# Two output tensors with alternating expert tiles, and four transfers started at other points of a convolution-attention-experts kernel

## The chip, the cores and the metric

The kernel runs on one core of a Trainium2 chip. The time is that of one execution of the whole program on the device, in microseconds; lower is better. Each kernel is run several times and the median counts.

## What is computed

The input `x` is two images of 256 channels by 64 x 64 points. One convolution-like layer with sampled attention, one linear attention layer and one mixture of experts follow each other. The change touches the last two. Cut to what matters, the reference for the experts is:

```python
xf = x.reshape(-1, 256)                        # 8192 tokens, normalised over the channels
probs = softmax(xf @ gate_w + gate_b)          # 8 experts
top2_vals, top2_idx = top_k(probs, 2)
cw = zeros((N, 8)).at[arange(N)[:, None], top2_idx].add(top2_vals)
for w1, b1, w2, b2, we in experts:             # each token goes to two experts
    acc += we[:, None] * (gelu(xf @ w1 + b1) @ w2 + b2)
```

The result is added to the layer's input. The attention layer forms, per head and token, a gated running sum of outer products of keys and values and multiplies the queries by it; for the change it matters only that it goes over the tokens in 16 turns in order, each with one chunk of `x` of 128 x 1024 numbers (512 KB).

## The kernel before, in words

The program is a row of phases, each a block with one instruction stream per engine; a barrier stands between two blocks. The order within an engine is the order in which the code is written, and semaphores hold an engine until another has come far enough. The convolution's phases (`conv_layer`) take about the first 1846 us and are not touched. `attn_phase` and `ffn_phase` follow.

**Attention** (`attn_phase`, from line 960). SyncE (`sp`) waits until VectorE and GpSimd have cleared eight buffers (line 1080), then loads 16 constants (line 1082), 16 small blocks into the cleared buffers `s_blk` and `wg_blk` (lines 1085 and 1086), then chunk 0 of x in the first call of `turn` (line 1091). All engines wait for the 32 constants. `schedule` (line 1057) calls `turn(t, p, a, b, c)` for t from -1 to 16: part `a` prepares chunk t+1, part `b` works on chunk t, part `c` finishes chunk t-1. Turn -1 has only `a`, turn 0 has `a` and `b`. In each turn SyncE loads the chunk that is prepared one turn later, loads x again for the residual (line 1094) and stores the finished chunk (line 1096). ScalarE begins the phase with one DMA that has nothing to do with attention (line 1343): it writes an empty row into each of the 18176 rows of `slots` in DRAM, 18.8 MB. An empty row has weight zero and names one of 128 spare output rows. The semaphore `cleared` tells GpSimd in the expert phase that it has landed.

**Experts** (`ffn_phase`, from line 1634). ScalarE starts the loads of all weights into `all_w` (lines 1848 and 1849, 9.3 MB) and SyncE those of nine constants (lines 1722 and 1723, `names` last). The tokens are two segments of 8 units of 512 tokens. For each unit TensorE turns the chunk (line 1783) and multiplies it with the gate weights (line 1788), ScalarE copies the tokens out (`tok`, line 1860) and takes a root (`std`, line 1862), VectorE normalises, and SyncE stores the tokens into `out` (line 1731), which is the residual. After the last unit of a segment `route(s)` on VectorE computes for each token which two slots it goes to; slots are grouped by expert in tiles of 128 rows, 71 tiles per segment. GpSimd then deals: 2 x 32 indirect DMAs per segment write the rows (256 values, 8 weights, a token number) to `slots` (line 1751 for segment 0; for segment 1 line 1756, two of them ahead of each of the first 32 tiles).

**The tile stage** takes the 142 tiles in order. For tile i: SyncE loads its rows into one of five buffers `xt` (line 1740), which waits until the scatter of tile i-5 has landed, and for tiles 0 and 71 until all deals of the segment have. TensorE turns it (line 1809, `flip`), multiplies with the first weights (line 1820) and the second (line 1830); it turns tile i+2 and does the first layer of tile i+1 before the second layer of tile i. ScalarE does the copies and Gelu. VectorE copies the weights of the tile's expert (`bring`, line 2030, 128 x 2316) and gives the result `res` (line 2045), one of three buffers. GpSimd adds the result to the output by an indirect DMA with addition (line 1764):

```python
pool.wait_ge(dve_y.sem, dve_y.upto(0, f"res{i}"))
if i:
    pool.wait_ge(added, 16 * i)
```

The second wait keeps two scatters from touching the same token at once: a token of a segment has two experts and so stands in two tiles, and an addition that reads a row which another has yet to write would lose one of them. Tiles of different segments never share a token, but the spare rows are shared, and there is one count `added`.

Of the kernel before, what the change touches and what calls it, by code (L numbers as in the profile page):

```python
# [12 lines left out]
P = 128  # L13
# [946 lines left out]
def attn_phase(nc, x_dram, out_dram, slots, empty_rows, cleared, wq, wk, wv, wo, qb, kb, vb, ob, gate_weight, gate_bias, kv_scale, qk_scale,  # L960
# [4 lines left out]
    with ExitStack() as ctx:  # L965
# [376 lines left out]
        def _(act):  # L1342
            act.dma_start(slots.rearrange("(n p) w -> p n w", p=P), empty_rows.unsqueeze(1).to_broadcast([P, TILES, ROW])).then_inc(cleared, 16)
# [6 lines left out]
            def turn(t, p, a=True, b=True, c=True):  # L1350
# [73 lines left out]
                for i in range(STEPS):  # L1424
# [10 lines left out]
                    if a:  # L1435
                        side(i)
            schedule(act, turn)
# [190 lines left out]
SPARE = BATCH * TOKENS  # L1628
# [5 lines left out]
def ffn_phase(nc, x_dram, out_dram, slots, cleared, experts, gate_w, gate_b, ones_mean, ones, before, identity, ramp, restart, names):  # L1634
# [3 lines left out]
    with ExitStack() as ctx:  # L1638
# [75 lines left out]
        added = sem("added")  # L1714
# [5 lines left out]
        def _(sp):  # L1720
            for dst, src in consts:
                sp.dma_start(dst[:], src).then_inc(ready, 16)
            sp.dma_start(names_sb[:], names.bitcast(I32)).then_inc(ready, 16)
            for u in range(units):
# [3 lines left out]
                if u >= 1:  # L1728
                    sp.wait_ge(act_t.sem, act_t.upto(0, f"tok{u - 1}"))
                    mine = out_dram[(u - 1) * CHUNK:u * CHUNK].rearrange("(b p) w -> p b w", p=P)  # L1730
                    sp.dma_start(mine, x_tok[(u - 1) % 3][:]).then_inc(tok_stores[(u - 1) % 3], 16)
            sp.wait_ge(act_t.sem, act_t.upto(0, f"tok{units - 1}"))
            mine = out_dram[(units - 1) * CHUNK:units * CHUNK].rearrange("(b p) w -> p b w", p=P)
            sp.dma_start(mine, x_tok[(units - 1) % 3][:]).then_inc(tok_stores[(units - 1) % 3], 16)
            for i in range(TILES):
                if i % SEG_TILES == 0:
                    sp.wait_ge(dealt[i // SEG_TILES], 16 * 2 * NB)
                if i >= 5:
                    sp.wait_ge(added, 16 * (i - 4))
                sp.dma_start(xt[i % 5][:], slots[i * P:(i + 1) * P]).then_inc(xt_loads[i % 5], 16)  # L1740

        @block.gpsimd
        def _(pool):
# [9 lines left out]
            for i in range(TILES):  # L1753
                if i < NB:
                    for c in range(2):
                        pool.indirect_dma_start(slots, bass.IndirectOffsetOnAxis(index[1][:, c, i:i + 1], 0),  # L1756
                                                rows[1][:, i], None).then_inc(dealt[1], 16)
                if i == 0:
                    for k in range(3):
                        pool.wait_ge(tok_stores[k], 16 * len(range(k, units, 3)))  # L1760
                pool.wait_ge(dve_y.sem, dve_y.upto(0, f"res{i}"))
                if i:
                    pool.wait_ge(added, 16 * i)
                pool.indirect_dma_start(out_dram, bass.IndirectOffsetOnAxis(xt[i % 5][:, ID_AT:ID_AT + 1].bitcast(I32), 0),  # L1764
                                        res[i % 3][:], None, compute_op=ALU.add).then_inc(added, 16)
            pool.wait_ge(added, 16 * TILES)
# [78 lines left out]
        def _(act):  # L1845
            for tr in (act_t, act_route, act_xT, act_hid):
                tr.credit(act)
            act.dma_start(all_w[:, 0:E // 2], experts[:, 0:E // 2]).then_inc(weights, 16)
            act.dma_start(all_w[:, E // 2:], experts[:, E // 2:]).then_inc(weights, 16)

# [4 lines left out]
            for u in range(units):  # L1855
# [7 lines left out]
                if u == SEG_UNITS - 1:  # L1863
                    exponent(0)
            exponent(1)
# [23 lines left out]
        def _(v):  # L1889
# [135 lines left out]
            def bring(i):  # L2025
                e = v.value_load(owner[0:1, i:i + 1], min_val=0, max_val=E - 1)
# [5 lines left out]
            def give(i):  # L2032
# [10 lines left out]
                if i >= 3:  # L2043
                    v.wait_ge(added, 16 * (i - 2))
# [41 lines left out]
def ununits(rows):  # L2086
    return np.ascontiguousarray(rows[:SPARE].reshape(UNITS, BATCH, UNIT, WIDTH).transpose(1, 3, 0, 2).reshape(BATCH, 256, 64, 64))
# [97 lines left out]
```

## Time and profile before

| | |
|---|---|
| median of 3 runs | 4003.81 us (3985.74, 4003.81, 4007.34) |
| the profiled execution, its own time | 3996.56 us |
| its span from first to last instruction | 3994.8 us |
| TensorE, weight loads, VectorE, ScalarE, GpSimd busy | 82%, 65%, 63%, 44%, 47% |
| mean granted TensorE clock | 0.908 of full |

The busy shares are means over very different phases. The slices of the page show where an engine is the limit and where all of them wait; the chain of waits tells what released the work that ended last; the timeline gives the single instructions.

### The profile page before, as it was taken

The numbers are of one execution on the slowest core, as the hardware profiler recorded it, in microseconds if no ns is written. First come the engines' busy times: TensorE is split into PE (matmuls) and PEld (weight loads), VectorE is DVE, ScalarE is ACT, GpSimd is POOL, SyncE is SP. The second block draws the span as 40 slices with busy tenths as digits, with TensorE's granted clock in tenths as the row PEclk, the third lists the DMA queues.
The fourth block names the chain that finished last, engine by engine and source line by source line (L and its number), as shares of the span: only waits on it lengthen the run. The fifth ranks groups of instructions, "written<-read, shape, count | busy, mean of one in ns | idle before, by whom it ended". The sixth has DMA issues, their size and how long they took to land. (4 is left out here: it accounts for less than half of the span.)

```text
span 3994.8 us, 109680 instructions
## 1 busy us (share of the span) xinstructions
PE 3280.0 (82%) x44204; PEld 2597.1 (65%) x44204; DVE 2508.3 (63%) x4181; ACT 1751.4 (44%) x2837; POOL 1889.3 (47%) x816
## 2 busy tenths in 40 slices
PE   4699999995799999992888888888887547788887
PEld 2399999992499999990444444444444546677776
DVE  5566767663566767662576877876878454445454
ACT  3566666663566666661333333333332112233332
POOL 6466766660266667661233333333333068633333
PEclk9899999998899999996889888888888559999999
DMA  5254444446344444449600000000000544433333
GB/s 190 80 118 89 107 103 97 105 97 223 89 98 99 98 107 98 98 97 237 125 17 33 17 23 28 17 22 29 17 23 17 211 160 99 88 56 57 56 58 49
DMA packets 138740, 342.77 MB, mean 86 GB/s; under 512 B 26096, under 2 KB 92016, under 8 KB 120304
## 3 DMA queue, kind: packets, MB, share of 16 engines
q1 hardware_dynamic: 90272, 257.02, 25.1%
q0 software_dynamic: 29472, 49.63, 6.3%
q10 hardware_dynamic: 18480, 28.75, 3.1%
q8 instruction: 383, 6.28, 0.7%
q14 instruction: 133, 1.09, 0.1%
HBM read 191.28 MB, written 94.11 MB: 71 GB/s over the span
## 5 line engine op out<-in xcount | busy, mean ns | idle before, releaser
L1136 POOL TENSOR_TENSOR at_pair<-at_q,at_v 128x1024 f32<-128x1024 f32 (+15 forms) x256 | 355.6, 1392 | 703.8 <-PE at_paired L1306 703.7
L633 POOL TENSOR_SCALAR sa_hy<-sa_hy 128x2048 f32<-128x2048 f32 x66 | 502.1, 7607 | 380.3 <-ACT sa_hy L733 380.3
L663 PE MATMUL sa_out<-sa_A,cl_v_table 128*128 128x128 f32 x4224 | 526.6, 281 | 7.1 <-issue 4.4
L710 PE MATMUL sa_pairs<-sa_hx_own,sa_ahy 128*64 128x128 f32 x8192 | 499.9, 275 | 4.6 <-issue 2.5
L663 PEld LDWEIGHTS sa_out<-sa_A,cl_v_table 128*128 128x128 f32 x4224 | 490.1, 193 | 20.3 <-issue 3.9
L836 DVE COPY sa_A<-sa_pairs 128x1024 f32<-128x1024 f32 x256 | 313.4, 1224 | 268.1 <-PE sa_pairs L710 268.1
L710 PEld LDWEIGHTS sa_pairs<-sa_hx_own,sa_ahy 128*64 128x64 f32 x8192 | 445.0, 138 | 5.1 <-issue 5.0
L1764 POOL DMA_INDIRECT out<-ffn_res,ffn_xt x142 | 238.5, 1680 | 368.4 <-DMA out<-ffn_res,ffn_xt 292.5
L721 ACT COPY sa_scores<-sa_singles 128x512 f32<-128x512 f32 x528 | 281.3, 586 | 217.8 <-PE sa_singles L657 217.8
L630 POOL TENSOR_TENSOR sa_hx<-cl_ramp,cl_where 128x2048 f32<-128x2048 f32 x66 | 240.9, 3651 | 247.4 <-POOLq L239 180.1
L682 PE MATMUL sa_singles<-sa_scores,sa_hy_t 128*64 128x64 f32 x8192 | 287.5, 228 | 53.0 <-ACT sa_hy_t L740 44.4
L682 PEld LDWEIGHTS sa_singles<-sa_scores,sa_hy_t 128*64 128x64 f32 x8192 | 266.6, 142 | 70.5 <-issue 44.9
L1820 PE MATMUL ffn_turned<-ffn_xT,ffn_first_rows 128*128 128x128 f32 x2272 | 290.2, 283 | 0.1
L1820 PEld LDWEIGHTS ffn_turned<-ffn_xT,ffn_first_rows 128*128 128x128 f32 x2272 | 277.3, 199 | 0.5 <-DVE ffn_first_rows L2030 0.5
L1599 DVE TENSOR_TENSOR at_weighed<-at_gk,at_paired 128x64 f32<-128x64 f32 (+14 forms) x240 | 165.6, 690 | 178.3 <-PE at_paired L1306 174.1
L1830 PE MATMUL ffn_turned<-ffn_first_rows,ffn_hidden 128*128 128x256 f32 x1136 | 273.5, 385 | 0.0
L740 ACT ACTIVATE sa_hy_t<-sa_wy 64x2048 f32<-64x2048 f32 x132 | 252.1, 1910 | 21.0 <-DVE sa_hx_own L791 12.3
L1603 DVE TENSOR_TENSOR at_acc<-at_acc,at_weighed 128x64 f32<-128x64 f32 (+14 forms) x240 | 254.1, 1059 | 8.2
L1306 PE MATMUL at_paired<-at_pair,at_s_blk 64*64 64x256 f32 (+15 forms) x4096 | 207.3, 321 | 62.1 <-DVE at_weighed L1599 36.2
L1878 ACT ACTIVATE ffn_hidden<-ffn_turned,ffn_first_rows 128x128 f32<-128x128 f32 x568 | 162.0, 368 | 213.3 <-PE ffn_turned L1820 213.3
L2030 DVE COPY ffn_first_rows<-ffn_all_w 128x2316 f32 x142 | 196.1, 1382 | 88.8 <-issue 88.4
L808 DVE TENSOR_TENSOR sa_ahy<-sa_hx,sa_singles 128x512 f32<-128x512 f32 x256 | 174.7, 683 | 104.5 <-PE sa_singles L682 104.2
(311 smaller groups left out, 5880.6 us busy)
## 6 DMA issues: line engine op xcount, KB each, us to landing
sa_wy<-rows_y SPq DMA_DIRECT2D x136, 512.0 KB, 6.3
sa_hx_own<-sa_hx SPq DMA_DIRECT2D x264, 256.0 KB, 4.6
slots<-in_c_empty ACTq DMA_DIRECT2D x1, 18815.0 KB, 110.6
ffn_xt<-slots SPq DMA_DIRECT2D x142, 132.5 KB, 2.1
ffn_all_w<-in_f_experts ACTq DMA_DIRECT2D x2, 4632.0 KB, 18.9
gn_x<-in_x_in SPq DMA_DIRECT2D x8, 1024.0 KB, 9.2
pr_x<-in_x_in SPq DMA_DIRECT2D x16, 512.0 KB, 4.4
base<-pr_base SPq DMA_DIRECT2D x16, 512.0 KB, 2.9
```

The source lines that it names most:

```text
L630: return nc.gpsimd.tensor_tensor(buf, grid, places, ALU.subtract)
L633: return nc.gpsimd.tensor_scalar(buf, buf, 1.0, 1.0, ALU.min, ALU.subtract)
L663: mm = nc.tensor.matmul(out_ps[:, 0:P], v_table[:, x], A[:, x], start=(x == 0), stop=(x == HS - 1), skip_group_check=True)
L682: mm = nc.tensor.matmul(singles[64 * h:64 * h + 64, k % 3, j * 64:j * 64 + 64], hy_t[:, p, a, h].rearrange("q r n -> q (r n)"), scores[:, ...
L710: mm = nc.tensor.matmul(pairs[64 * h:64 * h + 64, k % 2, j * P:(j + 1) * P], ahy[:, a], hx_own[:, :, a * SIDE + h * HS:a * SIDE + h * HS + ...
L721: return copy(scores[:, :, k * G8:k * G8 + G8], singles[:, (4 + k) % 3].rearrange("q (x n) -> q n x", n=64))
L740: return nc.scalar.activation(hy_t[mine, p, :, :, r], wy[mine], ACT.Relu, bias=1.0, scale=-1.0)
L836: nc.vector.tensor_copy(A[:, :, k * 32:(k + 1) * 32], pairs[:, k % 2].rearrange("q (n x) -> q x n", x=HS)).then_inc(dve_t.done(f"a{k}"), 1)
L1136: nc.gpsimd.tensor_tensor(dst, q_part, v_part, ALU.mult).then_inc(pool_b.done(f"pair{i}"), 1)
L1603: nc.vector.tensor_tensor(mine, mine, weighed[:].rearrange("p h g n -> p (h g) n")[:, :, 0:GROUP - far], ALU.add).then_inc(dve_b.done(f"ad ...
L1820: mm = nc.tensor.matmul(hid_ps[i % 2][:, m], w_buf[i % 3][:, at:at + P], xT[i % 2][:, k], start=(k == 0), stop=(k == H - 1))
L1830: mm = nc.tensor.matmul(y_ps[i % 2], hidden[i % 2][:, m], w_buf[i % 3][:, at:at + WIDTH], start=(m == 0), stop=(m == M - 1))
```

## The change

It does six things.

1. SyncE opens attention with chunk 0 of x and the 16 constants, and waits for the cleared buffers only then, ahead of the 16 small blocks. Turn -1 no longer loads a chunk.
2. ScalarE issues the clearing of `slots` at the end of turn 0 (`b and not c`) and no more at the phase's start.
3. ScalarE issues the two weight loads after unit 14's root, and no more at the phase's start.
4. `out` becomes `out0` and `out1`, one for each segment with 128 spare rows each; the token numbers count from 0 in both. The host joins them.
5. The tiles are taken in the order `ORDER`: tiles 0 to 31 of segment 0, then one of segment 0 and one of segment 1 in turn for 78 tiles, then the last 32 of segment 1. The numbers of buffers and steps go by the position k in this order.
6. `added` becomes one count for each segment. A scatter waits for the scatter ahead of it in its own segment; a buffer is reused when its own scatter has landed (`landed`). The load at position 33, the first of segment 1, waits for the segment's deals.

```diff
@@ attn_phase, sync
-            sp.wait_ge(zeroed, n_zeroed)
+            sp.dma_start(x_sb[:], chunk_of(x_dram, 0)).then_inc(x_loads.sem, 16)
             for dst, src in consts:
                 sp.dma_start(dst[:], src).then_inc(ready, 16)
+            sp.wait_ge(zeroed, n_zeroed)
...
-                if a:
+                if a and (b or c):
                     sp.wait_ge(dve_a.sem, dve_a.last_turn(t + 1, "center"))
@@ attn_phase, scalar
-            act.dma_start(slots.rearrange("(n p) w -> p n w", p=P), empty_rows.unsqueeze(1).to_broadcast([P, TILES, ROW])).then_inc(cleared, 16)
...
+                if b and not c:
+                    act.dma_start(slots.rearrange("(n p) w -> p n w", p=P), empty_rows.unsqueeze(1).to_broadcast([P, TILES, ROW])).then_inc(cleared, 16)
@@ ffn_phase
-SPARE = BATCH * TOKENS
+SPARE = SEG_UNITS * CHUNK
+ALONE = SEG_BLOCKS
+ORDER = ([(0, i) for i in range(ALONE)] + [(s, i) for k in range(SEG_TILES - ALONE) for s, i in ((0, ALONE + k), (1, k))]
+         + [(1, i) for i in range(SEG_TILES - ALONE, SEG_TILES)])
...
+        added = [sem(f"added{s}") for s in range(SEGMENTS)]
+
+        def landed(k):
+            s, i = ORDER[k]
+            return added[s], 16 * (i + 1)
@@ sync, loads of the tiles
+            for k, (s, i) in enumerate(ORDER):
+                if i == 0:
+                    sp.wait_ge(dealt[s], 16 * 2 * NB)
+                if k >= 5:
+                    sp.wait_ge(*landed(k - 5))
+                at = (s * SEG_TILES + i) * P
+                sp.dma_start(xt[k % 5][:], slots[at:at + P]).then_inc(xt_loads[k % 5], 16)
@@ gpsimd
+            for k, (s, i) in enumerate(ORDER):
+                if k < NB:
...
+                pool.wait_ge(dve_y.sem, dve_y.upto(0, f"res{k}"))
                 if i:
-                    pool.wait_ge(added, 16 * i)
+                    pool.wait_ge(added[s], 16 * i)
+                pool.indirect_dma_start(outs[s], bass.IndirectOffsetOnAxis(xt[k % 5][:, ID_AT:ID_AT + 1].bitcast(I32), 0),
+                                        res[k % 3][:], None, compute_op=ALU.add).then_inc(added[s], 16)
@@ scalar
-            act.dma_start(all_w[:, 0:E // 2], experts[:, 0:E // 2]).then_inc(weights, 16)
-            act.dma_start(all_w[:, E // 2:], experts[:, E // 2:]).then_inc(weights, 16)
...
+                if u == units - 2:
+                    act.dma_start(all_w[:, 0:E // 2], experts[:, 0:E // 2]).then_inc(weights, 16)
+                    act.dma_start(all_w[:, E // 2:], experts[:, E // 2:]).then_inc(weights, 16)
@@ vector
                 if i >= 3:
-                    v.wait_ge(added, 16 * (i - 2))
+                    v.wait_ge(*landed(i - 3))
```

The rows below are instructions in the order in which an engine takes them, with line, what is written and read, the shape, and the semaphores waited for. First SyncE at the opening of attention, before and then with the change (`at_zeroed` counts the cleared buffers, `at_dve_a` is VectorE's progress):

```order
L1082 DMA at_wq<-in_a_wq 128x512 [waits at_zeroed]
L1082 DMA at_wk<-in_a_wk 128x512
L1082 DMA at_wv<-in_a_wv 128x512
...
L1085 DMA at_s_blk<-in_a_kvs 32x32
L1086 DMA at_wg_blk<-in_a_wg 32x32
L1091 DMA at_x<-after_conv 128x1024 [waits at_dve_a] x2
```

```order
L1080 DMA at_x<-after_conv 128x1024
L1082 DMA at_wq<-in_a_wq 128x512
L1082 DMA at_wk<-in_a_wk 128x512
...
L1082 DMA at_wgb<-in_a_wgb 128x1
L1086 DMA at_s_blk<-in_a_kvs 32x32 [waits at_zeroed]
L1087 DMA at_wg_blk<-in_a_wg 32x32
...
L1092 DMA at_x<-after_conv 128x1024 [waits at_dve_a]
```

Chunk 0 went from last to first, and the wait for the cleared buffers from ahead of all 33 loads to ahead of the 16 small ones.

GpSimd in the tile stage, before at tiles 30 to 141 and then with the change at positions 31 to 37 (`ffn_dve_y` is VectorE's progress with the results):

```order
L1756 DMA slots<-ffn_rows,ffn_index 18176x265 x2
L1764 DMA out<-ffn_res,ffn_xt 8320x256 [waits ffn_added,ffn_dve_y]
L1756 DMA slots<-ffn_rows,ffn_index 18176x265 x2
L1764 DMA out<-ffn_res,ffn_xt 8320x256 [waits ffn_added,ffn_dve_y] x111
```

```order
L1779 DMA out<-ffn_res,ffn_xt 4224x256 [waits ffn_added0,ffn_dve_y] x2
L1779 DMA out<-ffn_res,ffn_xt 4224x256 [waits ffn_dve_y]
L1779 DMA out<-ffn_res,ffn_xt 4224x256 [waits ffn_added0,ffn_dve_y]
L1779 DMA out<-ffn_res,ffn_xt 4224x256 [waits ffn_added1,ffn_dve_y]
L1779 DMA out<-ffn_res,ffn_xt 4224x256 [waits ffn_added0,ffn_dve_y]
L1779 DMA out<-ffn_res,ffn_xt 4224x256 [waits ffn_added1,ffn_dve_y]
```

The instructions are as many as before; what changed is which scatter each one waits for, the one ahead or the one before that.

## Rows read from the trace of the kernel before

**Rows 1.** Page, part 4: the chain that ended last, share of the span by line

```profile
DMA out<-ffn_res,ffn_xt 11%; POOL slots L1751 2%; DMA ffn_xt<-slots 1%; PE ffn_turned L1820 1%; PE ffn_turned L1830 1%; POOL slots L1756 1%; DMA ffn_names<-in_c_names 1%; POOL out L1764 1%; PE ffn_router L1788 0%; PE ffn_turned L1783 0%; PE ffn_xT_ps L1809 0%; DVE ffn_biased L2037 0%; DVE ffn_stats L1906 0%; DVE ffn_first_rows L1916 0%; ACT ffn_x_tok L1860 0%
```

**Rows 2.** Timeline, attention's opening: start us, length us, engine, line, what, [idle before <-releaser]

```profile
1845.90 0.70 ACTq L1343 DMA_DIRECT2D slots<-in_c_empty  x1
...
1849.56 6.92 POOL L1106 MEMSET at_upto_group<- 128x8192 f32 x1
...
1869.75 0.48 SPq L1085 DMA_DIRECT2D at_s_blk<-in_a_kvs  x1
...
1878.06 0.31 SPq L1086 DMA_DIRECT2D at_wg_blk<-in_a_wg  x1
...
1889.63 3.75 PE L1171 MATMUL at_bank<-at_x,at_ones 128*128 128x512 f32 x4 [61.88 <-DMA at_x<-after_conv]
```

**Rows 3.** DMA issues, whole run: tensors, queue, count, KB each, median us to landing

```profile
slots<-in_c_empty ACTq DMA_DIRECT2D x1, 18815.0 KB, 110.6
...
ffn_xt<-slots SPq DMA_DIRECT2D x142, 132.5 KB, 2.1
...
ffn_x<-after_attention SPq DMA_DIRECT2D x16, 512.0 KB, 4.5
...
slots<-ffn_rows,ffn_index POOLq DMA_INDIRECT x64, 3.0
...
ffn_names<-in_c_names SPq DMA_DIRECT2D x1, 32.0 KB, 22.6
```

**Rows 4.** Timeline, opening of the expert phase

```profile
3110.67 0.49 SPq L1723 DMA_DIRECT2D ffn_names<-in_c_names  x1
...
3133.31 1.02 PE L1774 MATMUL ffn_router<-ffn_gw,ffn_mean 128*128 128x8 f32 x4 [31.45 <-DMA ffn_names<-in_c_names]
```

**Rows 5.** Windows: bounds, length, busy us of each engine, PEclk, DMA share, GB/s

```profile
3107.00:3133.00 26.00, 0.00 (x0) 0.00 (x0) 0.00 (x0) 0.00 (x0) 0.00 (x0) 0.50 0.97 395
3213.00:3258.00 45.00, 26.59 (x116) 24.58 (x116) 35.51 (x130) 7.33 (x12) 34.33 (x36) 0.50 0.62 207
```

**Rows 6.** Timeline, end of dealing, unit 14, end of routing

```profile
3278.21 0.96 POOL L1751 DMA_INDIRECT slots<-ffn_first_rows,ffn_index  x1 [0.30 <-issue]
...
3232.70 0.21 ACT L1862 ACTIVATE ffn_rstd<-ffn_rstd 128x4 f32<-128x4 f32 x1 [2.09 <-DVE ffn_rstd L1911]
...
3258.24 0.20 DVE L2011 TENSOR_SCALAR ffn_owner<-ffn_of_tile 128x71 int32<-128x71 f32 x1
```

**Rows 7.** Timeline, first expert tiles

```profile
3292.73 0.35 DVE L2045 TENSOR_SCALAR ffn_res<-ffn_biased,ffn_weight 128x256 f32<-128x256 f32 x1
...
3293.55 1.37 DVE L2030 COPY ffn_first_rows<-ffn_all_w 128x2316 f32 x1 [0.46 <-issue]
...
3293.92 2.47 POOL L1764 DMA_INDIRECT out<-ffn_res,ffn_xt  x1 [12.20 <-DVE ffn_res L2045]
...
3296.47 0.35 DVE L2045 TENSOR_SCALAR ffn_res<-ffn_biased,ffn_weight 128x256 f32<-128x256 f32 x1
...
3300.55 0.44 PE L1809 MATMUL ffn_xT_ps<-ffn_ident,ffn_xt 128*128 128x128 f32 x2 [1.11 <-DMA ffn_xt<-slots]
...
3305.27 0.35 DVE L2045 TENSOR_SCALAR ffn_res<-ffn_biased,ffn_weight 128x256 f32<-128x256 f32 x1
```

**Rows 8.** Timeline, tiles 55 and 56

```profile
3576.20 1.56 POOL L1764 DMA_INDIRECT out<-ffn_res,ffn_xt  x1 [2.94 <-DMA out<-ffn_res,ffn_xt]
3582.41 2.31 POOL L1764 DMA_INDIRECT out<-ffn_res,ffn_xt  x1 [4.65 <-DVE ffn_weight L2041]
...
3584.11 3.08 PE L1820 MATMUL ffn_turned<-ffn_xT,ffn_first_rows 128*128 128x128 f32 x16
```

**Rows 9.** Timeline, tiles 31 and 109

```profile
3458.99 0.96 POOL L1756 DMA_INDIRECT slots<-ffn_rows,ffn_index  x1 [0.30 <-DMA out<-ffn_res,ffn_xt]
3460.26 1.61 POOL L1764 DMA_INDIRECT out<-ffn_res,ffn_xt  x1 [0.30 <-issue]
...
3835.31 1.92 POOL L1764 DMA_INDIRECT out<-ffn_res,ffn_xt  x1 [2.92 <-DMA out<-ffn_res,ffn_xt]
```

More of the change, by code:

```diff
@@ L1631, with ffn_phase @@
 FAR = 65536.0
-def ffn_phase(nc, x_dram, out_dram, slots, cleared, experts, gate_w, gate_b, ones_mean, ones, before, identity, ramp, restart, names):
+def ffn_phase(nc, x_dram, outs, slots, cleared, experts, gate_w, gate_b, ones_mean, ones, before, identity, ramp, restart, names):
     E, H, B4, NB, M = EXPERTS, HALVES, 4, SEG_BLOCKS, 4
@@ L1752, in _ @@
                                                     rows[s][:, blk], None).then_inc(dealt[s], 16)
[L1753 to L1754 removed]
+            for k, (s, i) in enumerate(ORDER):
+                if k < NB:
                     for c in range(2):
[L1756 to L1761, printed above, removed]
[L1762 to L1766 removed]
+                        pool.indirect_dma_start(slots, bass.IndirectOffsetOnAxis(index[1][:, c, k:k + 1], 0),
+                                                rows[1][:, k], None).then_inc(dealt[1], 16)
+                if k == 0:
+                    for j in range(3):
+                        pool.wait_ge(tok_stores[j], 16 * len(range(j, units, 3)))
+                pool.wait_ge(dve_y.sem, dve_y.upto(0, f"res{k}"))
+                if i:
+                    pool.wait_ge(added[s], 16 * i)
+                pool.indirect_dma_start(outs[s], bass.IndirectOffsetOnAxis(xt[k % 5][:, ID_AT:ID_AT + 1].bitcast(I32), 0),
+                                        res[k % 3][:], None, compute_op=ALU.add).then_inc(added[s], 16)
+            for s in range(SEGMENTS):
+                pool.wait_ge(added[s], 16 * SEG_TILES)
         @block.tensor
@@ L2025, in bring @@
             def bring(i):
-                e = v.value_load(owner[0:1, i:i + 1], min_val=0, max_val=E - 1)
+                tile = ORDER[i][0] * SEG_TILES + ORDER[i][1]
+                e = v.value_load(owner[0:1, tile:tile + 1], min_val=0, max_val=E - 1)
                 if i >= 3:
@@ L2086, in ununits @@
 def ununits(rows):
-    return np.ascontiguousarray(rows[:SPARE].reshape(UNITS, BATCH, UNIT, WIDTH).transpose(1, 3, 0, 2).reshape(BATCH, 256, 64, 64))
+    return np.ascontiguousarray(rows.reshape(UNITS, BATCH, UNIT, WIDTH).transpose(1, 3, 0, 2).reshape(BATCH, 256, 64, 64))
 def attn_arrays(i, pre=""):
@@ L2136, in ffn_arrays @@
     ], 2)
-    names = np.arange(BATCH * TOKENS, dtype=np.int32).reshape(SEGMENTS, SEG_BLOCKS, P).transpose(2, 0, 1)
+    names = np.tile(np.arange(SPARE, dtype=np.int32).reshape(1, SEG_BLOCKS, P), (SEGMENTS, 1, 1)).transpose(2, 0, 1)
     empty = np.zeros((P, ROW), np.int32)
@@ L2163, in build @@
     slots = nc.dram_tensor("slots", (TILES * SLOT_TILE, ROW), F32, kind="Internal").ap()
-    out = nc.dram_tensor("out", (SPARE + P, WIDTH), F32, kind="ExternalOutput").ap()
+    outs = [nc.dram_tensor(f"out{s}", (SPARE + P, WIDTH), F32, kind="ExternalOutput").ap() for s in range(SEGMENTS)]
     with nc.semaphore("slots_cleared") as cleared:
@@ L2167, in build @@
         attn_phase(nc, x1, x2, slots, d["c_empty"], cleared, *[d[n] for n in ATTN_ARGS])
-        ffn_phase(nc, x2, out, slots, cleared, *[d[n] for n in FFN_ARGS])
+        ffn_phase(nc, x2, outs, slots, cleared, *[d[n] for n in FFN_ARGS])
 def kernel(**inputs):
@@ L2183 @@
     r = run(nc, [{f"in_{k}": a for k, a in arrays.items()}], core_ids=[0])
-    return ununits(r.results[0]["out"])
+    return ununits(np.concatenate([r.results[0][f"out{s}"][:SPARE] for s in range(SEGMENTS)]))
```

14 lines of the change are left out of this document (5 added, 9 removed).

## The prediction

> **What bounds the kernel now.** I read the page's chain of waits first. The kernel is a row of phases with a barrier between each two, so a saving at the opening of a phase moves the end by itself, and one within a phase only on what ends that phase. Of the shares of the chain that are charged to single lines, the largest by far is one DMA: the scatter-add of an expert tile into the output, 11% of the span, some 440 us [rows 1]. 142 of them stand one after another, each held until the one before has landed.
>
> In the steady part the sequence is a fixed 4.5 us: the issue takes 1.56 us, then GpSimd sits idle 2.94 us until the landing [rows 8]. TensorE could go faster: the results of tiles 0 and 1 come 3.74 us apart (3292.73 and 3296.47 [rows 7]), before any wait for a buffer. From tile 31 (3460.26) to tile 109 (3835.31) it took 375 us for 78 tiles, 4.81 each [rows 9]. The excess over 4.5 are late issues such as the one at 3582.41, which is 6.2 us after the one before it, 1.7 too late [rows 8]; I count nine in the stretch. The profile names no believable cause for them (the result was ready long before).
>
> Then the openings. Attention opens at 1845.9 with a transfer of 18.8 MB that takes 110.6 us [rows 2, 3], and its first matmul comes at 1889.63, released by x, the last load issued [rows 2]. The expert phase opens at 3107 with 9.3 MB of weights; the engines do nothing [rows 5] until 3133.31, when the last constant lands [rows 4], and in that time the DMA engines are 0.97 busy [rows 5].
>
> **The change, part by part.**
>
> *Attention's opening.* x and 16 constants no longer stand behind the clearing of GpSimd's buffers, which ends at 1849.56 + 6.92 = 1856.5 [rows 2]. Issued from 1846, 17 loads at the 0.52 us of the 16 small ones ((1878.06 - 1869.75) / 16 [rows 2]) are out by 1855. So the 16 small ones start at 1856.5 and are issued by 1864.8. Without the 18.8 MB a small transfer should land in about 3 us (3.0 for a deal, 4.5 for 512 KB [rows 3]): 1867.8, 0.5 more for VectorE's scaling, first matmul at 1868.5. Gain 1889.6 - 1868.5 = **21 us**. Bounds: 15 if landings stay at 9 us, 25 if the issues go at 0.35.
>
> *The clearing in its new place* starts when turn 0 is over and lies over turns 1 and 2. ScalarE's issue took 0.70 us [rows 2]; I cost that at nothing. The slack of the loads covers it: a turn lasts (3107 - 1890) / 17 = 72 us [rows 2, 5], x and x_again are asked for about a turn ahead, so they may take ten times their 4.5 us before anyone waits. If the cover were gone, each of two turns would pay up to 10 us. GpSimd asks for `cleared` only a thousand microseconds later.
>
> *The expert phase's opening.* Without the weights the names, issued at 3110.67, should land in 3 to 4.5 us in place of 22.6 [rows 3, 4]: start at 3114.5, gain 3133.3 - 3114.5 = **19 us** (16 to 20). All that follows moves with it: unit 14's step on ScalarE from 3232.70 to 3213.7, the end of routing from 3258.4 to 3239, the last deal from 3278.21 to 3259 [rows 6].
>
> *The weights in their new place* start at 3214 and need 9.26 MB / 395 GB/s = 24 us [rows 5], so they are in at about 3240, before VectorE needs them: the tile stage waits for the last deal anyway, 3259 and its landing. The cost is to the deals: the constants hardly moved while the weights ran, 22.6 us for 32 KB [rows 3], and the deals now stand where those stood. If GpSimd goes on issuing and they catch up in the 20 us behind, this is free. If its queue fills and it stops, the deals shift by up to 24 us. Below nothing is excluded, since nothing here gets faster. I take **3 us lost**, near the free end, since the DMA work, 0.62 of 45 us and 24 us at 0.97 [rows 5], adds up to 51 us where 45 and the 20 behind are to be had.
>
> *The tile stage.* With an output and a count for each segment, tile k of the alternating stretch waits for tile k-2, which is long down. What is late next? The loads: `xt` has five buffers, so load k waits for scatter k-5, and TensorE turns tile k before it finishes k-2. That is a ring of three tiles. The first tiles show it at work without the serial wait: result 0 at 3292.73, scatter at 3293.92, the turn of tile 5 at 3300.55, result 3 at 3305.27 [rows 7]. 12.54 us for three tiles is 4.18 each, above TensorE's 3.74.
>
> In that ring the scatter's issue took 2.47 us, not 1.56: it starts 0.4 us after VectorE's copy of the next expert's weights (3293.55, 1.37 us [rows 7]), and in the serial part it starts after that copy is over. It will be so for each tile now. That speaks against the change. The Trainium skill has it as a rule (SBUF — State Buffer, section "SBUF: two separate sides"): a GpSimd-issued DMA has its descriptors written by GpSimd, which is locked out while VectorE runs such a copy. The trace agrees: 3293.55 + 1.37 + 1.56 = 3296.5, and the issue ended at 3293.92 + 2.47 = 3296.4 [rows 7, 8]. Without the lock the ring would be (12.54 - 0.91) / 3 = 3.88 and the sum 23 us lower.
>
> The nine late issues I keep at 1.7 us each, 15 us, since they are not explained by the wait that goes, and add half-clock matmuls behind about half of them: sixteen took 3.08 us after the one of rows 8, so some 1.5 more than at full clock, 7 us in all. So 78 x 4.18 + 22 = 348 us for 375: gain **27 us**. Bounds: nothing, if scatters in pairs land later, and 78 x (4.81 - 3.74) = 83 us if only TensorE counts.
>
> *The new wait.* Load 33 is the first of segment 1 and waits for all its deals; the last is issued only after scatter 30, at 3458.99, and lands 3.0 us after it [rows 3, 9] at 3462.0. Before, that wait stood at load 71. SP's queue is held, and behind it TensorE: load 2.1 [rows 3], turn to result 4.72 (3305.27 - 3300.55 [rows 7]), 1.5 for a half clock after the gap, 1.19 from result to scatter as at tile 0 [rows 7]: 3471.5 where it was 3460.26 [rows 9]. **11 us lost**, once (9 to 14). The first 32 tiles and the last 32 keep their serial wait and their time.
>
> **Sum.** -21 - 19 + 3 - 27 + 11 = -53 us. The profiled execution ran 3996.56 us (span 3994.8), so the change should run in **3943 us**. That execution is 7 us under the median shown, 4003.81, and the runs spread over 22 us.
>
> **Rivals.**
>
> 1. *The deals are held by the weights.* For: 22.6 us landings beside them [rows 3], 64 deals in a row. Against: 20 us behind the weights in which to catch up. Price 20 in place of 3: 3960 us.
> 2. *The pairs gain nothing.* Two scatter-adds in flight share the GpSimd queue and the same DMA engines; if the second lands no sooner than in turn, the 4.81 stays and the new wait remains: 3943 + 27 = 3970 us. Against: DMA engines are mostly idle in this stage and the deals, which do not wait for each other, go at one per 1.3 us (0.96 and 0.30 [rows 6]). This is also the case in which the change does not do what it says.
> 3. *TensorE is the bound.* If the copy does not lock and late issues drain behind the slack: 3.74 to 4.05 per tile, 57 to 83 us gained in place of 27: 3887 to 3913 us. Against: results 0 to 3 [rows 7].
> 4. *The other side: ScalarE is held while the clearing runs.* Its place is the end of turn 0: were ScalarE's queue to stand until most of the 110.6 us transfer is handed out, turn 1 would start up to 110 us late: 3943 + 110 = 4053 us. It turns the result slower than before from 54 us of hold. Against: the issue took 0.70 us in the trace, and ScalarE's next instructions ran while that transfer was under way.
>
> **How the numbers follow.** The sum as worked out: 0.48, with its own spread from 3925 to 3958. Rival 1: 0.20. Rival 2: 0.13. Rival 3: 0.13. Rival 4: 0.03, and 0.03 for a give-back elsewhere that leaves the time where it was. The range from 3900 to 3976 takes in rivals 1 and 2, the upper part of rival 3 and the unknown bounds. About 0.5% (20 us) is what a measurement of this kernel can tell from no change. Faster by more than that, under 3984 us: 0.94; within it 0.03; slower 0.03.
>
> **What would show it.** First matmul of attention some 22 us after the phase opens, not 44. The experts' constants in by 8 us after the opening. The deals still 1.3 us apart at unit 14. Scatter issues of 2.3 to 2.5 us and 4.2 us apart between tiles 34 and 109, with GpSimd's wait for the scatter gone there and back in the last 32 tiles; one gap of over 10 us on TensorE at tile 33. I am wrong if the alternating stretch runs at 4.8 or under 4.1 a tile, if GpSimd's deals spread, or if turns 1 and 2 are longer than the others.

## The result, and the profile of the changed kernel

The changed kernel runs in 3907.19 us (median of 4 runs, 3900.89 to 3909.09), where the kernel before, on the same chip, ran in 4004.87: ratio 0.9764, 95% interval 0.9740 to 0.9788. The forecast was 3943 with a range of 3900 to 3976, so direction and range held, but the fall is 98 us and not 53. The spread that the prediction gave its own sum, 3925 to 3958, does not hold the time; it lies where only rival 3 led. The profiled execution ran 3909.09 us (span 3906.8, mean granted clock 0.913), 87.5 under that of before.

**Attention's opening** in the timeline (start us, length us, engine, line, what), against [rows 2]:

```profile
1843.70 0.34 SPq L1080 DMA_DIRECT2D at_x<-after_conv  x1
...
1851.20 0.43 SPq L1082 DMA_DIRECT2D at_wgb<-in_a_wgb  x1
1854.25 0.34 SPq L1086 DMA_DIRECT2D at_s_blk<-in_a_kvs  x1
...
1861.36 0.41 SPq L1087 DMA_DIRECT2D at_wg_blk<-in_a_wg  x1
...
1863.56 3.43 PE L1172 MATMUL at_bank<-at_x,at_ones 128*128 128x512 f32 x4 [36.89 <-DVE at_wg_blk L1450]
```

The first matmul comes 19.9 us after the phase opens (1863.56 - 1843.70), where it took 43.7 (1889.63 - 1845.90). x is no longer what it waits for; the last small constant is.

**Attention's turns 2 and 3** (counted between ScalarE's squares from the first one on, as in all that follows; the kernel's own count, which the prediction uses and which stands in "behind turn 0", calls the same two 1 and 2), windows of the changed kernel, then of the kernel before (us, then busy us and instructions of PE, PEld, DVE, ACT, POOL, then granted clock, DMA share, GB/s):

```profile
1985.00:2062.00 77.00, 61.50 (x638) 33.98 (x636) 55.86 (x88) 24.54 (x41) 25.90 (x18) 0.89 1.09 195
2062.00:2143.00 81.00, 65.25 (x645) 36.90 (x646) 56.43 (x89) 24.55 (x41) 25.86 (x18) 0.83 0.40 84
```

```profile
2010.00:2085.00 75.00, 63.35 (x647) 35.55 (x646) 56.20 (x90) 24.64 (x42) 25.86 (x18) 0.86 0.06 23
2085.00:2162.00 77.00, 62.27 (x645) 35.01 (x644) 56.48 (x90) 24.59 (x42) 25.82 (x18) 0.87 0.06 22
```

The clearing (114.2 us, issued at 1978.26) lies over these two turns. VectorE, ScalarE and GpSimd do the same work; the turns are 2.9 and 3.9 us longer (measured between the first ScalarE instructions of the turns: 77.47 and 80.80 for 74.58 and 76.87).

**The expert phase's opening**, against [rows 4, 5]: the names are issued 3.7 us after the opening at 3092.11, and ScalarE's first instruction follows 6.4 us later.

```profile
3095.80 0.43 SPq L1737 DMA_DIRECT2D ffn_names<-in_c_names  x1
...
3102.25 1.01 ACT L1873 COPY ffn_x_tok<-ffn_turned 128x1024 f32<-128x1024 f32 x1 [22.77 <-PE ffn_turned L1799]
```

That is 10.1 us after the opening; before it was 29.6 (3136.35 - 3106.74).

**Weights and deals**, against [rows 6]: the two weight loads go out at 3198.67 and 3199.08 and land in 22.0 us, in the middle of the deals.

```profile
3162.72 1.09 POOL L1766 DMA_INDIRECT slots<-ffn_first_rows,ffn_index  x1 [91.86 <-DVE ffn_passed L2022]
...
3244.27 0.96 POOL L1766 DMA_INDIRECT slots<-ffn_first_rows,ffn_index  x1 [0.30 <-issue]
...
3260.97 2.48 POOL L1779 DMA_INDIRECT out<-ffn_res,ffn_xt  x1 [13.20 <-DVE ffn_res L2062]
```

First to last deal took 81.55 us with the weights beside them and 81.41 before (3278.21 - 3196.80). From the last deal to the first scatter: 16.7 us, before 15.7. That 1 us is not in every execution: the nine with the weights beside the deals have 15.4 to 17.0 us there, the five without 15.6 to 15.8.

**The tile stage**, timeline around the first pair, against [rows 8, 9]:

```profile
3423.36 1.60 POOL L1779 DMA_INDIRECT out<-ffn_res,ffn_xt  x1 [0.30 <-issue]
...
3429.07 1.27 SPq L1755 DMA_DIRECT2D ffn_xt<-slots  x3
...
3431.28 0.69 PE L1825 MATMUL ffn_xT_ps<-ffn_ident,ffn_xt 128*128 128x128 f32 x2 [13.30 <-DMA ffn_xt<-slots]
...
3439.20 1.68 POOL L1779 DMA_INDIRECT out<-ffn_res,ffn_xt  x1 [11.68 <-DVE ffn_res L2062]
```

Scatters 30 and 31 are 15.84 us apart, before 5.12: the new wait takes 10.7. Scatter 109 starts at 3746.25, so tiles 31 to 109 take 307.05 us, **3.94 per tile** for 4.81. One tile of that stretch:

```profile
3459.70 0.35 DVE L2062 TENSOR_SCALAR ffn_res<-ffn_biased,ffn_weight 128x256 f32<-128x256 f32 x1
3460.33 1.68 POOL L1779 DMA_INDIRECT out<-ffn_res,ffn_xt  x1 [2.06 <-DVE ffn_res L2062]
3460.51 1.37 DVE L2047 COPY ffn_first_rows<-ffn_all_w 128x2316 f32 x1 [0.47 <-issue]
```

The scatter starts 0.63 us after the result's instruction, not 1.19 as at tile 0 [rows 7]. With that it is 0.18 us ahead of VectorE's copy, not 0.4 behind, and its issue takes 1.68 us, not 2.47.

Scatters 45 and 77 go otherwise. There VectorE's copy starts 0.4 us later than in the others; this is 45:

```profile
3494.82 2.31 POOL L1779 DMA_INDIRECT out<-ffn_res,ffn_xt  x1 [2.06 <-DVE ffn_res L2062]
...
3495.39 1.66 DVE L2047 COPY ffn_first_rows<-ffn_all_w 128x2316 f32 x1 [0.85 <-issue]
```

The scatter is first here too, by 0.57 us, and yet its issue takes 2.31 us; the copy takes 1.66 and not 1.37.

The parts, predicted and as the two traces have them (us):

| part | predicted | in the traces |
|---|---|---|
| attention's opening | -21 | -23.9 |
| clearing over turns | 0 | +7.9 (turns 0 to 3) |
| expert opening | -19 | -19.5 |
| weights beside deals | +3 | +1.0 |
| tiles 31 to 109 | -27 | **-68.0** |
| new wait at the first pair | +11 | +10.7 |
| sum | -53 | -91.8 |

The rest, up to the 88.0 us between the two spans, is small: attention opens 2.2 us sooner, one late turn has 3.1 us more, the first and last serial tiles 2.0 more. The 10 us between this and the medians is within the spread of the runs of before (3985.74 to 4007.34).

### The profile page after: what moved, and what is told of

Read it like the earlier page. It is cut to its first block and busy times, and to the rows that moved or that the text cites. A ratio compares the mean times of both kernels' runs of the same rounds, so it can differ in the third digit from the quotient of the medians.

```text
span 3906.8 us, 109680 instructions
## 1 busy us (share of the span) xinstructions
PE 3264.3 (84%) x44204; PEld 2591.1 (66%) x44204; DVE 2510.6 (64%) x4181; ACT 1752.7 (45%) x2837; POOL 1893.1 (48%) x816
## 5 line engine op out<-in xcount | busy, mean ns | idle before, releaser
L682 PEld LDWEIGHTS sa_singles<-sa_scores,sa_hy_t 128*64 128x64 f32 x8192 | 266.9, 142 | 72.5 <-issue 46.2
## 6 DMA issues: line engine op xcount, KB each, us to landing
slots<-in_c_empty ACTq DMA_DIRECT2D x1, 18815.0 KB, 114.2
```

The lines of the kernel that those rows point to most:

```text
L682: mm = nc.tensor.matmul(singles[64 * h:64 * h + 64, k % 3, j * 64:j * 64 + 64], hy_t[:, p, a, h].rearrange("q r n -> q (r n)"), scores[:, ...
```

## The experiments

Every time below stands against runs of the kernel before on the same chip (medians 4002.22 for the first four, 3997.4 for the next four, 3997.27 for the last four). "The four intervals" are the 4 turns of attention from its first to its fifth ScalarE square.

**Attention's edits alone**, on the kernel before:

```diff
-            act.dma_start(slots..., empty_rows...)      # opening
+                if b and not c:                          # end of turn 0
+                    act.dma_start(slots..., empty_rows...)
...
-            sp.wait_ge(zeroed, n_zeroed)
+            sp.dma_start(x_sb[:], chunk_of(x_dram, 0)).then_inc(x_loads.sem, 16)
             for dst, src in consts: ...
+            sp.wait_ge(zeroed, n_zeroed)
...
-                if a:
+                if a and (b or c):
```

> The kernel before with attention's edits alone (x and 16 constants ahead of GpSimd's buffers, the clearing of the slots behind turn 0). Theory: the opening gives 24 us (first matmul 19.9 us after the phase opens, where it was 43.7), and the clearing over turns 2 and 3 costs 7, so about 17 us faster than before: 3987 where before runs 4004, ratio 0.996. In the trace turns 2 and 3 are 3 to 4 us longer each than in the kernel before (77.5 and 80.8 us where 74.6 and 76.9 stood). Rival: the longer turns belong to something else in the whole change, then turns 2 and 3 stay at 74.6 and 76.9 and 24 us are gained, ratio 0.994.

3988.0 us, ratio 0.9963 (0.9942 to 0.9983), the theory's value. First matmul 19.9 us after the opening; turns 2 and 3 took 77.05 and 78.08 us. The lengthening comes with attention's edits and not with the rest of the change; its size varies. The order of the loads was edited with it here; the run with the clearing back at the opening, below, keeps that order and loses the lengthening.

**The pairs alone**, both openings as before (the rest of the change left out):

> The two outputs and the alternating order alone, with both openings as before. Theory: the alternating stretch, tiles 31 to 109, gives 68 us (3.94 per tile where 4.81 stood), the new wait for the second segment's deals takes 11: 57 us faster, 3947 where before runs 4004, ratio 0.986. Rival: part of the stretch's gain comes from the weights' or the clearing's move; then it runs at 4.18 per tile (as the prediction had it) and the time is 16 us less than before, 3988. In the trace the scatter starts 0.6 us after the start of the result's instruction and takes 1.7 us under theory, 1.2 and 2.5 under the rival.

3941.35 us, ratio 0.9855 (0.9839 to 0.9871), 58 us of 57 expected. Tiles 31 to 109 took 305.7 us (3469.08 to 3774.82), 3.92 each, the gap at the first pair 15.3, the lag 0.63 and the issue 1.67. The stretch's gain owes nothing to the openings.

**The weights back at the opening**, the rest as changed:

```diff
+            act.dma_start(all_w[:, 0:E // 2], experts[:, 0:E // 2]).then_inc(weights, 16)
+            act.dma_start(all_w[:, E // 2:], experts[:, E // 2:]).then_inc(weights, 16)
...
-                if u == units - 2: ...
```

> The changed kernel with the weights loaded at the opening of the expert phase again. Theory: the 19.5 us of that opening come back, and the deals are no faster (they were not held by the weights): 3926 where the change runs 3907, ratio to before 0.981. The deals' 64 issues stay 1.275 us apart. Rival: the weights in their new place also held the end of routing or the last deals by some us; then less than 19 comes back, and the span from the last deal's issue to the first scatter is under 16 us where the change has 16.7.

3920.94 us, ratio 0.9802 (0.9785 to 0.9818). Opening to the first ScalarE instruction 29.7 us again (3114.43 - 3084.69), deals 81.45 us from first to last, last deal to first scatter 15.67. So the weights beside the deals cost 1 us in these two traces, and their move is worth 18 to 19 us in the traces; the medians alone give 15 (0.0038 x 4002) and intervals of 7 us either way.

**The clearing back at the opening**, the order of the loads as changed:

```diff
+            act.dma_start(slots..., empty_rows...)      # opening
...
-                if b and not c: ...
```

> The changed kernel with the clearing of the slots at the opening of attention again; x and the constants still go first. Theory: both parts of that opening share the gain. The clearing's bytes slow the loads beside them: x and the constants issued by 11 us into the phase, but landing 9 us after issue where 3 do without; first matmul about 29 us after the opening, so 9 us later than in the change (19.9), and turns 2 and 3 give back 7: 3909, about the time of the change. Rival: the order of the loads was worth nothing while the clearing runs: first matmul at 40 us or later, 3920 us, ratio 0.979.

3905.97 us, ratio 0.9759 (0.9742 to 0.9776). First matmul 31.0 us after the opening (1840.78), again released by the last small constant:

```profile
1871.74 3.75 PE L1172 MATMUL at_bank<-at_x,at_ones 128*128 128x512 f32 x4 [49.37 <-DVE at_wg_blk L1449]
```

So of the 23.9 us the order of the loads gives 12.7 with the clearing beside them, and taking the clearing away 11.1 more. But turns 2 and 3 fall back to 73.28 and 76.98. In the traces, moving the clearing gives 11.1 us at the opening and takes 6 to 8 from the turns; in the times, 0.9759 against the change's 0.9764, nothing of that is left that the intervals could show. **The order of the loads pays for certain; whether the clearing's move pays a few microseconds is open.**

**The copy made to win**, VectorE's read of the next expert's number put ahead of the result's last instruction:

```diff
...
+                e = name(i + 3) if i + 3 < TILES else None
                 nc.vector.tensor_scalar(res[i % 3][:], biased[:], weight[:], None, ALU.mult)...
+                if i + 3 < TILES:
+                    bring(i + 3, e)
...
```

> The changed kernel with VectorE's read of the next tile's expert number moved ahead of the result's last instruction, so that the copy of the expert's weights starts about 0.3 us sooner after the result, before GpSimd's scatter (which starts 0.63 us after the result's start). Theory (whoever is first has the port for its whole instruction): the copy now wins in every tile, the scatter's issue starts as before but lasts 2.3 to 2.5 us in place of 1.67, the ring of three tiles becomes about 0.8 us longer, so that the alternating stretch runs at 4.15 to 4.3 per tile: 16 to 28 us slower than the change, 3923 to 3935. Rival: scatter and copy do not hold each other; then the issue stays at 1.67, the stretch at 3.94 per tile and the time at 3907 or a little under.

3930.15 us, ratio 0.9838 (0.9809 to 0.9868). One tile:

```profile
3459.75 0.35 DVE L2065 TENSOR_SCALAR ffn_res<-ffn_biased,ffn_weight 128x256 f32<-128x256 f32 x1 [0.68 <-DVE ffn_weight L2060]
3460.02 1.36 DVE L2049 COPY ffn_first_rows<-ffn_all_w 128x2316 f32 x1
3460.38 2.43 POOL L1779 DMA_INDIRECT out<-ffn_res,ffn_xt  x1 [2.03 <-DVE ffn_res L2065]
```

The same work in the other order: the copy starts 0.36 us ahead of the scatter in place of 0.18 behind, and the issue takes 2.43 us in place of 1.68, in the mean of all tiles of the stretch (1.69 with the change). From scatter 31 to 109 (3430.44 to 3768.27) the stretch runs at 4.33 per tile. That is somewhat over the 4.15 to 4.3 expected, in part for a reason the row shows: the read itself now stands 0.68 us ahead of the result. The prediction's ring with both extras is (11.18 + 0.75 + 0.68) / 3 = 4.20, and what is left to 4.33 may be late results, as in the change (11.18 is worked out below). Of the two extras only the 0.75 us is the port's, and no run has one without the other. The effect is there; the prediction had scatter and copy in the wrong order.

**35 tiles ahead of the first pair**, for 32 (`ALONE = SEG_BLOCKS + 3`):

> The changed kernel with 35 tiles of the first segment ahead of the first pair in place of 32. The last deals of the second segment go out before scatter 31, and the first load that needs them (the one at place 35) waits for scatter 31 in any case... its own buffer's wait is for scatter 31, issued after them. Theory: the gap of 15.8 us between scatters 30 and 31 goes (10.7 us back, 5.1 stay), and three tiles more on either side stand in the serial wait, 6 x (4.67 - 3.94) = 4.4 us lost: 6 us faster than the change, 3901. Rival: the gap only moves to place 35, since the load is also asked for late there; then 4 us slower than the change, 3911, with a gap of over 12 us in the trace.

3896.42 us, ratio 0.9752 (0.9722 to 0.9781). The gap is gone and has not moved:

```profile
3420.53 1.60 POOL L1779 DMA_INDIRECT out<-ffn_res,ffn_xt  x1 [0.31 <-issue]
3425.70 2.56 POOL L1779 DMA_INDIRECT out<-ffn_res,ffn_xt  x1 [0.30 <-DVE ffn_share L2056]
3431.71 2.34 POOL L1779 DMA_INDIRECT out<-ffn_res,ffn_xt  x1 [3.45 <-DVE ffn_weight L2058]
3437.00 1.56 POOL L1779 DMA_INDIRECT out<-ffn_res,ffn_xt  x1 [2.95 <-DMA out<-ffn_res,ffn_xt]
3441.41 1.59 POOL L1779 DMA_INDIRECT out<-ffn_res,ffn_xt  x1 [2.85 <-DMA out<-ffn_res,ffn_xt]
3445.91 1.55 POOL L1779 DMA_INDIRECT out<-ffn_res,ffn_xt  x1 [2.90 <-DMA out<-ffn_res,ffn_xt]
```

The ratio is 0.0012 under the change's, 5 us, and too small for the intervals; the trace shows the mechanism, the time doesn't prove its size.

**Seven row buffers**, for five (`xt`, its semaphores, and load k waits for scatter k-7):

> The changed kernel with seven buffers for the tiles' rows in place of five, so that a load waits for the scatter seven tiles back. Theory: in the change results come 3.74 us apart where TensorE has its rows in time, and the rest up to 3.94 is TensorE's wait for a row load that waits for a scatter. With two more buffers that wait is gone: 3.75 to 3.78 per tile, 12 to 15 us faster than the change, 3893. Rival: the extra is in the scatters themselves (late issues that no buffer hides): the stretch stays at 3.9 and the time at 3907.

3881.49 us, ratio 0.9712 (0.9684 to 0.9741). Groups of instructions of the alternating stretch, TensorE's turn of the rows (count, busy us, mean ns, idle us before them and its releaser), first the change, then this kernel:

```profile
L1825 PE MATMUL ffn_xT_ps<-ffn_ident,ffn_xt 128*128 128x128 f32 x152 | 31.4, 288 | 9.0 <-DMA ffn_xt<-slots 8.6
```

```profile
L1825 PE MATMUL ffn_xT_ps<-ffn_ident,ffn_xt 128*128 128x128 f32 x152 | 29.0, 273 | 0.0
```

TensorE never waits for rows, and results come 3.73 us apart in all of tiles 34 to 107 but for two that are 0.24 late and made up at the next, none over 4.3. The first 30 tiles gained too, 147.4 us for 162.4, which I had not expected; the last 32 lost 7 (151.1 for 144.2, scatters 110 to 141), perhaps since the results before them no longer run late; no run asks it.

**The clearing in fifteen pieces**, one behind each of turns 0 to 14 (kernel's count); GpSimd waits for all fifteen:

```diff
-                if b and not c:
-                    act.dma_start(slots..., empty_rows...)
+                if b:
+                    piece = tiles[:, 126:] if not c else tiles[:, bass.ds((t - 1) * 9, 9)]
+                    if a:
+                        act.dma_start(piece, empty_rows...)
```

> The changed kernel with the clearing cut in pieces, 16 tiles behind turn 0 and 9 behind each of the fourteen turns of the loop, in place of one transfer of 18.8 MB behind turn 0. Theory: the 77.5 and 80.8 us of turns 2 and 3 are the price of the transfer's 1.09 DMA share beside them; with a tenth of it in each turn they come down to 73.3 and 77.0: 7 to 8 us faster than the change, 3900. Rival: each piece costs its turn what its share of bytes costs now, 8 us over fourteen turns, 0.6 each: the time stays at 3907.

3917.29 us, ratio 0.9808 (0.9780 to 0.9836): both were wrong, it is slower than in one piece. Turn 2 fell to 71.06 us, but later turns went 71.9 and 81.5 by turns for 73.2 and 77. From the first to the last square 1105.4 us passed, where eight executions with the clearing behind turn 0 took 1092 in the mean (1086.6 to 1095.8) and four with it at the opening 1087 (1084.4 to 1089.6). The pieces, of which there is one execution in profile, cost 18 us, one transfer 5. Why, no run here shows.

**Both improvements together**, seven buffers and 35 tiles:

> The changed kernel with seven row buffers and 35 tiles ahead of the first pair. The seven buffers alone took the alternating stretch from 3.93 to 3.73 per tile and the 32 first tiles from 162 to 147 us; the 35 tiles alone took the gap of 15.8 us away. Theory: they add, less six tiles at 4.57 in place of 3.73: 26 + 11 - 5 = 32 us faster than the change, 3875, ratio to before 0.968 to 0.970. Rival: with seven buffers the load at place 35 is asked for earlier and waits for the deals again, so that only the 26 us stay: 3886 with the six tiles' loss, and a gap of over 8 us between two scatters there.

3871.57 us, ratio 0.9696 (0.9672 to 0.9719), the best version, 32 us under the change on the same chip (3903.68). TensorE's window from 3426 to 3690 us, before that the same of the change and of the kernel before:

```profile
3460.00:3835.00 375.00, 316.15 (x2027) 273.98 (x2026) 186.13 (x390) 117.31 (x388) 128.55 (x78) 0.97 0.36 57
```

```profile
3447.00:3745.00 298.00, 289.05 (x1966) 259.18 (x1965) 180.44 (x377) 114.89 (x379) 128.04 (x76) 1.00 0.45 70
```

```profile
3426.00:3690.00 264.00, 264.00 (x1838) 245.87 (x1838) 169.03 (x352) 107.00 (x354) 122.56 (x72) 1.00 0.47 73
```

TensorE is busy 84, 97 and 100% of its stretch, at a granted clock of 0.97, 1.00 and 1.00 of 2.4 GHz: rival 3's bound, reached in full here and with seven buffers alone (287.00 of 287 us between 3425 and 3712).

**Seven buffers on the kernel before**, nothing else:

> The kernel before with seven row buffers in place of five and nothing else. It asks what the late issues in the serial sequence were (15 us in the prediction, cause unknown). Theory: they are rows that arrive late, because the load of tile k waits for scatter k-5; with two more buffers every scatter finds its result ready and the sequence runs at the fixed 4.57 per tile: 0.24 x 78 = 19 us in tiles 31 to 109, 15 in the first 30 tiles, little in the last: some 35 us faster, ratio 0.991. Rival: the late issues are GpSimd's or the queue's own: 4.81 per tile stays, ratio 1.000 (0.998 to 1.002).

3999.41 us, ratio 1.0011 (0.9999 to 1.0023): the theory fell. Results now stand ready 10 us ahead of their scatter, and the late ones are still there:

```profile
3459.28 1.66 POOL L1764 DMA_INDIRECT out<-ffn_res,ffn_xt  x1 [2.93 <-DVE ffn_res L2045]
...
3465.19 1.67 POOL L1764 DMA_INDIRECT out<-ffn_res,ffn_xt  x1 [4.25 <-DVE ffn_res L2045]
...
3469.85 1.66 POOL L1764 DMA_INDIRECT out<-ffn_res,ffn_xt  x1 [2.99 <-DVE ffn_res L2045]
```

The result that these rows name is that of two tiles on: VectorE had to wait for the same landing with it. What GpSimd waited for is the landing of the scatter ahead, which comes 4.25 us after the end of its issue in the late interval and 2.9 to 3.0 in the others. So here it is a landing that is late, not an issue.

The first 30 tiles gained 15 us here as well (146.5 for 161.2), but tiles 31 to 109 took 383.4 for 375.1 and the last 32 154.3 for 148.7. The issue is 1.66 where it was 1.56 in the serial part: scatter and copy are now both let go by the same landing and meet. The DMA queues in the window of the late interval, 3459.5 to 3465.5, and of one on time, 3474 to 3479 (queue, packets, MB, share of 16 engines):

```profile
q0 software_dynamic: 144, 0.13, 20.0%
q1 hardware_dynamic: 156, 0.15, 8.6%
q8 instruction: 1, 0.02, 1.0%
```

```profile
q0 software_dynamic: 144, 0.13, 23.9%
q1 hardware_dynamic: 144, 0.14, 9.3%
```

Between scatters 34 and 108 there are 18 intervals over 5.1 us. In 12 of them the landing is late (over 3.5 us from the end of the issue, where the median is 3.0). Of these 12, 10 hold a packet of this instruction queue, q8, and of the 62 other intervals 6 do; in the kernel before it is 8 of 10 late landings and 8 of the 64 others. The other six of the 18 have a long issue, 2.2 or 2.3 us, beside a copy that starts 0.5 or 0.6 us behind the scatter or ahead of it; in the kernel before 7 of 17 are of this kind. The Trainium skill (DMA: Bandwidth & Descriptors, section "Queues, rings and completion order") has each DMA engine take turns between its queues a packet at a time; a scatter on all engines would then wait for the one that also has the instruction queue's packet. The counts fit that, and it is only argued: no run removed the packets, and two of the late landings have none.

**The clearing a turn earlier**, `if a and not b` for `if b and not c`:

> The changed kernel with the clearing issued one turn earlier, behind the opening turn in place of behind turn 0, so that it lies over turns 0 and 1. Theory: the transfer costs whatever turn it lies over some 5 us, so turns 2 and 3 come down to 73.3 and 77 while turns 0 and 1 (46.5 and 69.9 us in the change) get 2 to 3 us longer each: the time of the change, within 4 us. Rival: only the full turns 2 and 3 pay (turn 0 has no second half): 5 us faster than the change.

3902.36 us, ratio 0.9771 (0.9748 to 0.9793). Turns 1 and 2 took 74.58 and 78.47 us for 69.9 and 77.5 in the change, turn 3 76.93 again. The transfer lengthens the turns that it lies over, whichever they are; the four intervals take 275.5 us here, 274.7 in the profile of the change.

**The change once more:**

> The changed kernel as it is, for the others of this call and for the spread. Theory: ratio to before 0.976, 3905 us. Of the trace: turns 2 and 3 of attention at 77 and 78 to 81 us, 3.93 per tile in the alternating stretch, 15.8 us between scatters 30 and 31. Rival: the 4 us of turn 3 above 77 belong to the one execution profiled; then the sum of both turns is 154 to 155 here.

3903.68 us, ratio 0.9766 (0.9744 to 0.9787). 306.3 us for tiles 31 to 109 (307.05), 16.2 at the first pair, turns 2 and 3 together 153.2, a little under what the rival names and 5 under the first profile's 158.3. Over all eight executions with the clearing behind turn 0 the four intervals take 271.5 us in the mean (268.7 to 274.7), in the four with it at the opening 265.6 (264.7 to 266.9): **6 us** in the mean, not the 7.9 of one pair of profiles.

## Why the prediction was right in direction and short in size

**Attention's opening** (-21, measured -23.9) went as worked out. The wait for GpSimd's buffers ended 10.6 us after the opening, in both the sum (1856.5 - 1845.9) and the trace (1854.25 - 1843.70). The rest was quicker: 0.475 us per issue for the 0.52 taken (which should have been 0.55, since 8.31 us are 15 steps and not 16), and the small constants of `wg_blk` landed in 1.6 us (median) where 3 were taken.

**The clearing** (0, measured +6). This step named its cover, the slack of the loads, and that cover held: no wait for x grew in the turns. The cost came past it, as TensorE's idle time for which the profile names no releaser ("issue"): in gaps of over 0.4 us it adds up to 10.6 us in these two turns, 3.2 in the kernel before. What holds TensorE there stays open; no run took it away. The bound of the prediction (up to 10 us for each of two turns) holds it.

**The expert opening** (-19, -19.5) and **the deals** (+3, +1.0) held, and rival 1 fell: 81.55 us of deals beside the weights, 81.41 without.

**The tile stage** (-27, measured -68.0) is the step that failed, and rival 3 came true at 3.94 per tile within its 3.74 to 4.05. The prediction gave it 0.13 and the sum 0.48, and the time falls in the stated range only because the range takes in that rival's upper part. The ring of three tiles is real, but its 12.54 us were read off tile 0. Two of its pieces are tile 0's own: GpSimd takes 1.19 us from the result's start there and 0.63 in nearly every tile of the stretch (0.75 to 0.81 in three), and, being late, it meets a copy already under way, so that the issue takes 2.47 and not 1.68. The steady ring is 12.54 - (1.19 - 0.63) - (2.47 - 1.68) = 11.19 us, with the 11.18 used above for 1.67: 3.73 per tile, the same as TensorE's 3.73 to 3.74. So the ring adds nothing to a tile, and has nothing to spare: whatever is late in it reaches the end. Results 31 to 109 take 15.3 us more than 3.74 each, 10.1 of it in ten gaps over 4.3, and with two more buffers that is gone. The term kept at 15 us for the late issues was thus right in size, but by luck: it was counted from late scatters of the serial sequence, which two more buffers leave as they are (ratio 1.0011), and the 15.3 us here go with two more buffers. The 7 us of half-clock matmuls behind them were not there (granted clock 1.00), and 78 x (4.18 - 3.74) = 34 us were too much in the ring: 34 + 7 make the 41 between 27 and 68.

The rule from the Trainium skill that the prediction leaned on (SBUF — State Buffer, section "SBUF: two separate sides") agrees with the runs where the copy is first: 0.25 to 0.5 us ahead of the scatter, it makes the issue 2.3 to 2.6 us long. What was missing is how far apart the two start. With the copy 0.18 us behind the scatter neither is held for long: 1.37 us for the copy, as alone, and 1.68 for the issue, 1.56 alone [rows 8]. But to be first is not enough for the scatter. In all fourteen profiles together the copy starts 0.5 to 1.2 us behind a scatter 166 times, and the issue takes 2.0 to 2.6 us each time; in nearly all of them it ends 0.08 us after the copy. [rows 8] has one, the 2.31 us at 3582.41, and the change has scatters 45 and 77. What makes the order of the change cheap is thus that its copy ends as early as the issue would. The same section has the one that starts first keep the ports for its whole instruction; the copy's 1.37 us, with the scatter 0.18 us ahead, do not show it.

**The new wait** (+11, +10.7) held, and three more tiles ahead of the pairs remove it.

**Rival 2** fell with 3.94 per tile, and **rival 4** too: ScalarE's instruction after the clearing's issue starts at 1978.74, 0.48 us after it (1978.26).

## What to carry to other kernels

The first trip round a ring is no measure of the steady one: GpSimd, after 12 us of waiting, started its scatter 0.56 us later than in the steady sequence, and so an order of two starts 0.2 to 0.4 us apart turned over. Where a term hangs on how far apart two engines start, write both values into the sum, and take the distance from the steady sequence rather than from the first tile.

A ring that is just as long as the bound next to it passes on everything that is late; two more buffers are then worth all of the jitter (15 us here), and nothing where a serial wait is the bound (ratio 1.0011).

A big transfer moved away from an opening is not free where it goes: here it took 6 us in the mean of the turns it lay over and gave 11 at the opening, a difference too small for the times to show, and in pieces it cost more than whole.

## What the runs showed of the hardware that I had not expected

- Start order of a GpSimd-issued scatter and a VectorE copy of 128x2316 float32: copy 0.36 us ahead, issue 2.43 us; copy 0.18 behind, 1.68; copy 0.5 to 1.2 behind, 2.0 to 2.6; no copy near, 1.56. The copy takes 1.36 or 1.37 in the first two cases, and up to 1.74 when it starts 0.5 to 0.9 behind.
- In the serial sequence 12 of 74 scatters land 0.7 to 1.8 us late with the results behind them ready for 10 us (seven buffers on the kernel before); 10 of these 12 intervals hold a packet of the instruction queue q8, 6 of the 62 others do.
- The 18.8 MB clearing beside the constants made them slow to land more than to issue: the last went out at 1861.43, 20.7 us after the opening (17.7 without), and the first matmul came 10.3 us after it, 2.2 without. The 4 KB constants of `wg_blk` took 10.0 us to land (median), 1.6 without.
